# Queries and keys computed transposed, with the rotation partners written by ScalarE to the other 64 partitions

## What was changed

The product stage now takes a chunk of 512 tokens at a time. Queries and keys come out with the channels on the partitions: the weights are the stationary side, the tokens the moving one, one job of 12 matmuls with 512 columns for the queries and one for the keys. Values are computed as before, token tiles on the partitions, in matmuls of 128 columns, four tiles to a bank. The columns of the weights are reordered on the host so that the first elements of all rotation pairs lie on partitions 0 to 63 and the second ones on 64 to 127. ScalarE evicts the bank once straight and, in two instructions of 64 partitions, once with the two halves of the partitions exchanged. VectorE multiplies the one by the cosine, GpSimd the other by the signed sine; VectorE adds them. ScalarE takes the high half, VectorE the low half, and three DMAs a job put the halves on the rows where the scores read them. The transposes and their evictions are gone. Tables of cosine and sine are loaded by chunk (512 KB), the weights of a group have one buffer in place of two.

```diff
...
-        wg = sb("wg", [P, 2, 2, KC, GW], F16)
+        wg = sb("wg", [P, 2, KC, GW], F16)
         wp16 = sb("wp16", [P, 2, KC, C], F16)
         qk = sb("qk", [P, 2, 2, HG, T], F16)
         v32 = sb("v32", [P, 2, NT, HG * HS], F32)
         prob = sb("prob", [P, 3, 2, 2, QC], F32)
         psum2 = sb("psum2", [P, 2, 2, QC], F32)
         bc = sb("bc", [P, 6, C], F32)
-        bg = sb("bg", [P, 2, GW], F32)
-        cos_sb = sb("cos_sb", [P, NT, HS // 2], F32)
-        sin_sb = sb("sin_sb", [P, NT, HS], F32)
+        bv = sb("bv", [P, HG * HS], F32)
+        bqk = sb("bqk", [P, NG * 2], F32)
+        turn = sb("turn", [P, 2, 2, QC], F32)
...
-        ropeA = sb("ropeA", [P, 2, 2 * HG, HS], F32)
-        ropeB = sb("ropeB", [P, 2 * HG, HS], F32)
-        ropeR = qk32[:].rearrange("p s (h two) n -> p s h two n", two=2)
-        qk16 = sb("qk16", [P, 3, HG, 2 * R], F16)
+        xr = sb("xr", [P, 2, QC], F32)
+        xw = sb("xw", [P, 2, QC], F32)
+        half = sb("half", [P, 2, 2, QC], F16)
...
+            def load_turn(S):
+                if S >= 2:
+                    sp.wait_ge(turned, 2 * (S - 1))
+                c = S % NC_
+                sp.dma_start(turn[:, S % 2], rope[:, :, c * QC:(c + 1) * QC]).then_inc(turn_ld[S % 2], 16)
+            def stack_halves(G, c, kind):
+                j = job(G, c, kind)
+                sp.wait_ge(lo_done, j + 1)
+                for r, a in enumerate((0, 0, 1) if kind == 0 else (0, 1, 0)):
+                    sp.dma_start(qk[r * HS:(r + 1) * HS, G % 2, kind, :, c * QC:(c + 1) * QC],
+                                 half[:, kind, a, :]).then_inc(stack_dma[kind], 16)
+            def qkv(G, before):
+                for c in range(NC_):
+                    if c > 0:
+                        stack_halves(G, c - 1, 1)
+                    if G < NG * B - 1 or c < NC_ - 1:
+                        load_turn(NC_ * G + c + 1)
+                    if c == 0 and before is not None:
+                        maxima_rows(before, before % 2)
+                    stack_halves(G, c, 0)
+                stack_halves(G, NC_ - 1, 1)
...
-            def rope_tile(G, t):
-                N = NT * G + t
-                pool.wait_ge(qkv_evac, N + 1)
-                pool.wait_ge(rope_r, wait_value(N - 1))
-                pool.tensor_tensor(
-                    ropeA[:, t % 2].rearrange("p n (m two) -> p n m two", two=2),
-                    qk32[:, t % 3].rearrange("p n (m two) -> p n m two", two=2),
-                    cos_sb[:, t:t + 1, :].rearrange("p o (m one) -> p o m one", one=1).to_broadcast(
-                        [P, 2 * HG, HS // 2, 2]), ALU.mult).then_inc(rope_a, 1)
+            def sines(G, c, kind):
+                j = job(G, c, kind)
+                S = NC_ * G + c
+                pool.wait_ge(turn_ld[S % 2], 16 * (S // 2 + 1))
+                pool.wait_ge(x_evac, j + 1)
+                pool.tensor_tensor(xw[:, j % 2, :], xw[:, j % 2, :], turn[:, S % 2, 1, :], ALU.mult).then_inc(sin_done, 1)
...
-            def second_hi(G, t):
-                N = NT * G + t
-                act.wait_ge(rope_r, N + 1)
-                act.wait_ge(qk_tr, wait_value(N - 2))
-                act.copy(qk16[:, t % 3, :, HS:2 * HS], ropeR[:, t % 3, :, 0, :])
-                act.copy(qk16[:, t % 3, :, R + 2 * HS:R + 3 * HS], ropeR[:, t % 3, :, 1, :]).then_inc(hi2_done, 1)
-            def transposed(G, par, t):
-                act.wait_ge(qk_tr, NT * G + t + 1)
-                act.copy(qk[0:R, par, :, :, t * P:(t + 1) * P].rearrange("p two h q -> p (two h) q"),
-                         ps_tr[t % 2][0:R, :].rearrange("p (n q) -> p n q", q=P)).then_inc(tr_evac, 1)
-            def qkv(G, par):
-                for t in range(NT):
-                    if t < NT:
-                        second_hi(G, t)
-                    if t >= 3:
-                        transposed(G, par, t - 3)
+            def leave_qk(G, g, c, kind):
+                j = job(G, c, kind)
+                act.wait_ge(qk_mm, j + 1)
+                act.wait_ge(lo_done, wait_value(j - 1))
+                bias = bqk[:, 2 * g + kind:2 * g + kind + 1]
+                for lo in (0, P // 2):
+                    hi = P // 2 - lo
+                    act.activation(xw[lo:lo + P // 2, j % 2, :], ps_scores[kind][hi:hi + P // 2, :], ACT.Identity,
+                                   bias=bias[hi:hi + P // 2, :], scale=1.0 / W_SCALE)
+                act.activation(xr[:, j % 2, :], ps_scores[kind][:, :], ACT.Identity, bias=bias,
+                               scale=1.0 / W_SCALE).then_inc(x_evac, 1)
+            def high(G, c, kind):
+                j = job(G, c, kind)
+                act.wait_ge(turned, j + 1)
+                act.wait_ge(stack_dma[kind], 48 * (NC_ * G + c))
+                act.copy(half[:, kind, 0, :], xr[:, j % 2, :]).then_inc(hi_done, 1)
+            def qkv(G, g, before):
+                for c in range(NC_):
+                    leave_qk(G, g, c, 0)
+                    if c > 0:
+                        high(G, c - 1, 1)
+                    leave_qk(G, g, c, 1)
+                    if c == 0 and before is not None:
+                        maxima(before)
+                    high(G, c, 0)
+                high(G, NC_ - 1, 1)
...
-            def qkv(G, g, par):
-                for t in range(NT + 2):
-                    N = NT * G + t
-                    if t < NT:
-                        dve.wait_ge(qkv_mm, N + 1)
-                        dve.wait_ge(hi2_done, wait_value(N if t == 0 else N - 1))
-                        src = ps_scores[(t + SHIFT) % NBK][:, 0:GW].rearrange("p (h n) -> p h n", h=HG)
-                        bias = bg[:, par, :].rearrange("p (h n) -> p h n", h=HG)
-                        dve.scalar_tensor_tensor(qk32[:, t % 3].rearrange("p (h two) n -> p h (two n)", h=HG),
-                                                 src[:, :, 0:2 * HS], 1.0 / W_SCALE, bias[:, :, 0:2 * HS],
-                                                 ALU.mult, ALU.add)
-                        dve.scalar_tensor_tensor(v32[:, par, t, :].rearrange("p (h n) -> p h n", h=HG),
-                                                 src[:, :, 2 * HS:3 * HS], 1.0 / W_SCALE, bias[:, :, 2 * HS:3 * HS],
-                                                 ALU.mult, ALU.add).then_inc(qkv_evac, 1)
-                    if 1 <= t <= NT:
-                        dve.wait_ge(rope_a, N)
-                        dve.tensor_tensor(ropeR[:, (t - 1) % 3].rearrange("p h two n -> p (h two) n"),
-                                          ropeA[:, (t - 1) % 2], ropeB[:], ALU.add).then_inc(rope_r, 1)
-                    if t >= 2:
-                        u = (t - 2) % 3
-                        dve.tensor_tensor(qk16[:, u, :, 2 * HS:3 * HS], ropeR[:, u, :, 0, :], qk16[:, u, :, 0:HS],
-                                          ALU.subtract)
-                        dve.tensor_tensor(qk16[:, u, :, R + HS:R + 2 * HS], ropeR[:, u, :, 1, :],
-                                          qk16[:, u, :, R:R + HS], ALU.subtract).then_inc(lo_done, 1)
-                    dve.drain()
-                    if t < NT:
-                        swapped = qk32[:, t % 3].rearrange("p n (m two) -> p n m two", two=2)[:, :, :, ::-1]
-                        dve.tensor_tensor(ropeB[:].rearrange("p n (m two) -> p n m two", two=2), swapped,
-                                          sin_sb[:, t:t + 1, :].rearrange("p o (m two) -> p o m two", two=2).to_broadcast(
-                                              [P, 2 * HG, HS // 2, 2]), ALU.mult)
-                    if 1 <= t <= NT:
-                        u = (t - 1) % 3
-                        dve.wait_ge(qk_tr, wait_value(N - 3))
-                        dve.tensor_copy(qk16[:, u, :, :].rearrange("p h (two r) -> p h two r", two=2)[:, :, :, 0:HS],
-                                        ropeR[:, u])
-                    dve.drain()
+            def cosines(G, c, kind):
+                j = job(G, c, kind)
+                S = NC_ * G + c
+                dve.wait_ge(turn_ld[S % 2], 16 * (S // 2 + 1))
+                dve.wait_ge(x_evac, j + 1)
+                dve.tensor_tensor(xr[:, j % 2, :], xr[:, j % 2, :], turn[:, S % 2, 0, :], ALU.mult)
+            def turned_sum(G, c, kind):
+                j = job(G, c, kind)
+                dve.drain()
+                dve.wait_ge(sin_done, j + 1)
+                dve.tensor_tensor(xr[:, j % 2, :], xr[:, j % 2, :], xw[:, j % 2, :], ALU.add).then_inc(turned, 1)
+            def low(G, c, kind):
+                j = job(G, c, kind)
+                dve.wait_ge(hi_done, j + 1)
+                dve.tensor_tensor(half[:, kind, 1, :], xr[:, j % 2, :], half[:, kind, 0, :], ALU.subtract).then_inc(lo_done, 1)
+            def leave_v(G, c):
+                dve.wait_ge(v_mm, NC_ * G + c + 1)
+                bias = bv[:].rearrange("p (o n) -> p o n", o=1).to_broadcast([P, TPC, P])
+                dve.scalar_tensor_tensor(v32[:, G % 2, TPC * c:TPC * (c + 1), :],
```

(161 more changed lines are left out.)

29 lines of the change are left out of this document (9 added, 20 removed).

## What the kernel has to compute

```python
h = layernorm(x) * (1 + ca) + sa               # sa, ca, ga, sb, cb, gb from silu(c) @ w_mod
qkv = h @ W_qkv + b_qkv                        # per head 32 columns each of q, k, v
q, k = rope(q), rope(k)                        # r0 = x0*cos - x1*sin; r1 = x0*sin + x1*cos
att = softmax(causal(q @ k.T / sqrt(32)))
x = x + ga * ((att @ v) @ W_proj + b_proj)     # ga, gb with a magnitude of at least 0.25
h = layernorm(x) * (1 + cb) + sb
out = x + gb * (layernorm(h) * ln_g + ln_b)
```

## Baseline

| | |
|---|---|
| time, median of three | 3607.25 us |
| the profiled execution | 3609.68 us, span 3607.9 us |
| TensorE matmul busy | 3197.5 us (89%) |
| VectorE busy | 2930.5 us (81%) |
| ScalarE busy | 1782.1 us (49%) |
| GpSimd busy | 1709.2 us (47%) |
| mean granted clock of TensorE | 0.95 of full speed |
| chain that ended last | TensorE 40%, VectorE 36%, issue 10% |

### Profiler output for the unedited kernel

The page is one execution under the profiler, slowest core; times in us unless marked ns, Lnnn a source line. Parts: engine busy times, 40 slices in busy tenths (PEclk is TensorE's granted clock), DMA queues, the critical chain, the costliest instruction groups (busy, mean ns, idle before and its releaser), DMA issues.

```text
span 3607.9 us, 62003 instructions
## 1 busy us (share of the span) xinstructions
PE 3197.5 (89%) x22176; PEld 1257.6 (35%) x22176; DVE 2930.5 (81%) x5670; ACT 1782.1 (49%) x3667; POOL 1709.2 (47%) x1385
## 2 busy tenths in 40 slices
PE   3699999999999989989989999989888999999895
PEld 1324343424343332424234243333424334243221
DVE  4797777897778888898888888888888888888667
ACT  3306565555645454564535445465544545444452
POOL 2403435372526455373654636455463554626444
PEclk8759999999999999999999999999999999999897
DMA  6000000110011000110110000011001010001022
GB/s 215 11 12 4 14 11 7 36 36 16 10 39 42 24 24 27 32 40 21 42 53 22 27 30 30 27 33 37 26 30 44 30 36 22 27 19 36 19 91 73
DMA packets 112173, 124.03 MB, mean 34 GB/s; under 512 B 18277, under 2 KB 85093, under 8 KB 110709
## 3 DMA queue, kind: packets, MB, share of 16 engines
q1 hardware_dynamic: 111864, 120.07, 10.4%
HBM read 83.02 MB, written 36.50 MB: 33 GB/s over the span
## 4 chain that ended last, share of the span: by engine, by line
PE 40%; DVE 36%; issue 10%; DVEq 6%; POOLq 2%; ACT 2%; POOL 1%; DMA 0%; SPq 0%; ACTq 0%
DVE mpart L843 11%; PE ring L1082 10%; PE ps_out L1132 9%; PE ps_scores L1118 7%; PE ps_den L1149 4%; DVE qk L820 4%; PE ring L1104 3%; PE ps_den L1155 3%; DVE wk L887 3%; DVE ropeB L828 3%; DVE qk L806 3%; DVE dsum L859 2%; DVE qk L815 2%; PE ps_scores L1059 2%; DVE wk L885 2%
## 5 line engine op out<-in xcount | busy, mean ns | idle before, releaser
L674 ACT ACTIVATE prob<-ps_scores 128x512 f32<-128x512 f32 (+3 forms) x2560 | 1267.5, 538 | 1113.6 <-PE ps_scores L1121 544.4
L843 DVE TENSOR_REDUCE mpart<-ring 128x1 f32<-128x512 f32 (+3 forms) x2560 | 1401.6, 598 | 337.0 <-PE ring L1085 180.4
L482 POOL TENSOR_TENSOR psum<-prob 128x1024 f32<-128x1024 f32 x360 | 868.0, 2432 | 320.6 <-ACT prob L674 160.9
L1082 PE MATMUL ring<-qk 96*128 96x512 f16 (+3 forms) x2560 | 895.7, 370 | 121.7 <-DVE mpart L843 108.9
L1118 PE MATMUL ps_scores<-qk 98*128 98x512 f16 (+3 forms) x2560 | 880.6, 357 | 53.7 <-ACT prob L674 49.6
L1132 PE MATMUL ps_out<-prob,v 128*32 128x512 f32 (+3 forms) x5120 | 609.8, 549 | 4.1 <-ACT qk L634 4.1
L1082 PEld LDWEIGHTS ring<-qk 96*128 96x128 f16 x2560 | 240.4, 99 | 951.1 <-DVE mpart L843 710.1
L1059 PE MATMUL ps_scores<-wg,hT 128*128 128x384 f16 x3072 | 536.7, 327 | 21.4 <-issue 13.6
L464 POOL TENSOR_TENSOR ropeA<-qk,cos_sb 128x256 f32<-128x256 f32 x256 | 198.6, 776 | 741.7 <-DVE v L809 736.8
L1118 PEld LDWEIGHTS ps_scores<-qk 98*128 98x128 f16 x2560 | 249.3, 99 | 360.1 <-ACT prob L674 226.6
L1059 PEld LDWEIGHTS ps_scores<-wg,hT 128*128 128x128 f16 x3072 | 291.7, 98 | 198.1 <-issue 24.2
(11 more groups left out here) (127 smaller groups left out, 3142.4 us busy)
## 6 DMA issues: line engine op xcount, KB each, us to landing
xs<-in_L_attn_x_dram SPq DMA_DIRECT2D x124, 256.0 KB, 2.7
attn_out_T<-ot SPq DMA_DIRECT2D x63, 256.0 KB, 2.1
otin<-attn_out_T SPq DMA_DIRECT2D x30, 512.0 KB, 4.5
out_dram<-x SPq DMA_DIRECT2D x60, 256.0 KB, 2.1
wg<-w_qkv_halves SPq DMA_DIRECT2D x16, 768.0 KB, 5.2
qk<-in_L_wmod_dram SPq DMA_DIRECT2D x1, 6144.0 KB, 27.1
bc<-modulation SPq DMA_DIRECT2D x4, 1536.0 KB, 8.9
hT<-in_L_attn_W_qkv_dram SPq DMA_DIRECT2D x1, 3072.0 KB, 10.7
```

The costliest lines, as they stand in the source:

```text
L482: pool.tensor_tensor(psum2[:, p], prob[:, s % 3, p], prob[:, (s + 1) % 3, p], ALU.add).then_inc(pair_sum, 1)
L674: act.activation(prob[:, s % 3, p, h % 2, 0:w], ps_scores[(HG * s + h) % NBK][:, 0:w], ACT.Exp, scale=SCALE).then_inc(exp_done, 1)
L843: dve.tensor_reduce(mpart[:, h, qt, kc:kc + 1], ring[n % NBK][:, 0:w], AX.X, ALU.max).then_inc(ring_free, 1)
L1082: mm = pe.matmul(ring[n % NBK][:, 0:w], qk[0:R, par, 0, h, qt * P:(qt + 1) * P], qk[0:R, par, 1, h, kc * QC:kc * QC + w], start=True, stop ...
```

## Timing with the edit

Change in run time: -4.4%.

The changed kernel took 3446.76 us, median of four runs (3444.86 to 3451.16), against 3607.1 us: ratio 0.9555, 95% interval 0.9538 to 0.9571, so 160 us or 4.5% faster. The span of the profiled execution is 3443.1 us against 3607.9 us.

The account below looks back on a forecast made before the run. TensorE was taken to bound the product stage. Stages (16 x 8.7 us) and boundaries (15 x 3.5 us) summed to 190 us gained, less 20 us for semaphore delays and late table loads: 3437 us, range 3395 to 3500.

Parts of the forecast that it names:

- TensorE sets the pace, and the transposes are the rest: Product stage before: TensorE limits its 41 us; some 31 us are products, transposes and small gaps the remainder.
- The length of the new stage: Product stage after: 8.1 us a chunk on TensorE, 32.3 us a stage, 8.7 us less than before.
- The loop of the other engines: From an eviction over sum, high and low half back to the buffer: about 7.5 us, under TensorE's 8.1 a chunk.
- the boundary: From the last product to the first value product: that value product about 6.5 us after the stage, 3.5 us less, 15 times.
- that hold on the cosine passes: VectorE's cosine passes in the changed stage, held beside GpSimd's product: up to 1.55 us each.
- The margin of 20 us: Taken off the summed gain of 190 us for semaphore delays and late table loads.
- The way to a slower kernel: Loop, stacking transfers or table loads stretch a chunk to 12 us: 60 us more, 3670 us; slower had chance 0.05.

Follow-up runs that it names:

- the short cosine product: Kernel before with GpSimd's cosine product on 32 of 256 columns, the rest of its output zero; 3558.64 us, ratio 0.9856.

## Review

### Why the time came out inside the range while the reason given for it was wrong

**The main cause.** In the kernel before, VectorE paced the product stage, not TensorE: seven passes for every 128 tokens came round in 2.70 us. Taking seven of the eight transposes of a tile away left the stage at 40.8 us (41.1 before) and the kernel at 3620.9 us against 3610.2, slower. Taking away only what held one VectorE pass, GpSimd's product beside it (0.76 to 0.33 us), gave 3558.6 us with all transposes in place; both cuts together gave 3541.8, 68 us less. VectorE in the middle of a stage of the kernel before, from one eviction to the next:

```profile
480.13 0.42 DVE L806 SCALAR_TENSOR_TENSOR qk<-ps_scores,bg 128x256 f32<-128x256 f32 x1
...
481.00 0.76 DVE L820 TENSOR_TENSOR qk<-qk 128x128 f16<-128x128 f32 x1
481.68 0.28 DVE L822 TENSOR_TENSOR qk<-qk 128x128 f16<-128x128 f32 x1
...
482.83 0.42 DVE L806 SCALAR_TENSOR_TENSOR qk<-ps_scores,bg 128x256 f32<-128x256 f32 x1
```

The change gains since the same 512 tokens now need one eviction loop of 8.8 us in place of four rounds of 2.70 us, 10.8 us, while the transposes and their copies fall away too. The stage then runs at TensorE's pace, 32.5 us in place of 41.1, and the 16 stages are 137.4 of the 164.8 us that the span lost. What each part gave beyond the 68 us of the two cuts was not tested one by one.

**"TensorE sets the pace, and the transposes are the rest" was the step that failed.** It divided the 41 us of the stage into 31 us of matmuls and the remainder on the same engine, and took a remainder that was small for proof. The same trace had VectorE's own round: twelve matmuls and eight transposes start within 1.95 + 0.45 = 2.4 us, a VectorE round takes 2.70 us. The mean over the stage, 41 / 16 = 2.56 us, lies between the two because the first four tiles run ahead into free banks, some 2 us apart, while the last nine start 2.70 us apart; so it fits neither exactly. The profile page of the kernel before named the limit as well, in the chain that ended last:

```profile
DVE mpart L843 11%; PE ring L1082 10%; PE ps_out L1132 9%; PE ps_scores L1118 7%; PE ps_den L1149 4%; DVE qk L820 4%; PE ring L1104 3%; PE ps_den L1155 3%; DVE wk L887 3%; DVE ropeB L828 3%; DVE qk L806 3%; DVE dsum L859 2%; DVE qk L815 2%; PE ps_scores L1059 2%; DVE wk L885 2%
```

The product stage's VectorE lines (L820, L828, L806, L815) have 12% of the span there, its matmuls (L1059) 2%. TensorE's busy share of 89% hides this: the Trainium skill, in "Trainium Kernel Development and Optimization", section "Performance Expectations", calls matmul busy time a bad metric for how close a kernel is to roofline, because matmuls are pipelined. Here, too, it told little of the limit: with 7 of 8 transposes gone TensorE was still at 86% busy, at a time that had not fallen.

**The length of the new stage was right.** 24 matmuls of 512 columns at 0.215 us and 48 of 128 at 0.06 us gave 8.1 us a chunk and 32.3 us a stage; measured 32.5 on the mean. TensorE's own part of that is 31.7 us, the stage's length with the sine product cut short; the rest is waits. This priced the new limit from columns, and for that it did not matter what the old limit had been: 16 x 8.7 = 139 us forecast, 137.4 measured. In the changed kernel the transposes do count: with 32 a chunk put back on TensorE the stage took 38.9 us and the kernel 55 us more.

**The loop of the other engines was undersized, and this cost the boundary.** It was put at about 7.5 us, under TensorE's 8.1. One turn in the changed kernel, from one partner eviction of the keys to the next:

```profile
422.27 1.38 ACT L660 ACTIVATE xw<-ps_scores,bqk 64x512 f32<-64x512 f32 x2 [1.54 <-DVE half L849]
...
423.67 0.69 ACT L662 ACTIVATE xr<-ps_scores,bqk 128x512 f32<-128x512 f32 x1
...
424.46 0.69 DVE L838 TENSOR_TENSOR xr<-xr,turn 128x512 f32<-128x512 f32 x1 [0.91 <-ACT xr L662]
424.50 1.78 POOL L496 TENSOR_TENSOR xw<-xw,turn 128x512 f32<-128x512 f32 x1 [2.87 <-ACT xr L662]
425.07 1.75 DVE L849 TENSOR_TENSOR half<-xr,half 128x512 f16<-128x512 f32 x1
...
426.92 1.38 ACT L660 ACTIVATE xw<-ps_scores,bqk 64x512 f32<-64x512 f32 x2 [2.06 <-DVE half L849]
...
428.90 0.61 ACT L670 CAST half<-xr 128x512 f16<-128x512 f32 x1
429.14 1.27 POOL L496 TENSOR_TENSOR xw<-xw,turn 128x512 f32<-128x512 f32 x1 [2.87 <-ACT xr L662]
429.54 1.42 DVE L849 TENSOR_TENSOR half<-xr,half 128x512 f16<-128x512 f32 x1 [1.33 <-ACT half L670]
...
431.06 1.38 ACT L660 ACTIVATE xw<-ps_scores,bqk 64x512 f32<-64x512 f32 x2 [1.55 <-DVE half L849]
```

It is 431.06 - 422.27 = 8.8 us. Six of the eight ScalarE passes of a chunk take 0.69 us, not the 0.59 us of a plain copy, and it is the low half that stands beside GpSimd's product and takes 1.75 and 1.42 us instead of 0.69; the forecast had put that hold on the cosine passes. That a loop longer than TensorE's chunk left the stage nearly as forecast was luck: the forecast had counted on a shorter one. Banks let TensorE run ahead, so the stage itself shows only 0.8 us of it, but the last evictions come late, and TensorE stands still for 2.06 and 3.29 us at the first scores. With the sine product cut to 32 columns the kernel took 3398.8 us, with one partner pass in place of two 3402.0 us, against 3446.8: what this loop overran still costs the changed kernel about 45 us. The value product was forecast 6.5 us behind the stage and came 9.2 us behind it.

**The sum came out by terms that made up for each other.** The boundaries were to give 15 x 3.5 = 52 us; they gave 26, and the attention steps took 14 back (part of the boundary's gain is only that the value product now stands ahead of the last score products of its step; how much is not separated). The clock does not explain those 14 us: with the transposes put back only 338 us ran at 1.2 GHz, before the change 361, and the attention steps still took 2206.0 us against 2186.7. The row maxima of the first group gave 13 us that had not been priced; before, the last transposes of that first stage had waited 7.6 and 4.5 us ahead of them. The margin of 20 us took most of the rest: forecast 3437 us, measured 3447.

**The way to a slower kernel did not occur.** It wanted chunks of 12 us by late transfers. The table of the last chunk did come after the eviction in the stage from 407.4 us (3.3 us of GpSimd's idle time ended with it), but the queries had been evicted only 0.5 us before, and the stage kept its length of 32.5 us.

### What to carry to other kernels

Before an engine is called the limit of a stage, write down the round of every engine for one tile, from one instruction to the same one in the next tile; where two rounds are close, taking work off the shorter one gives nothing (here 11 us were lost), taking it off the longer one gives only the distance to the next (here 52 us), and a change pays in full only if it shortens all of them. The lines of the chain that ended last tell more of this than busy shares do. The new time of a stage can be priced well from the engine that will limit it, even with the old limit misread; what lies behind the stage has to be priced from the slowest loop, for its lateness is paid there. A VectorE pass with two inputs in SBUF that can fall beside a GpSimd product of the same size is priced with what is left of that product on top of its own time: here 0.76 us for one of 0.28, and 1.42 to 1.75 us for one of 0.69.

### What the runs showed of the hardware

- A VectorE pass with two SBUF inputs and a GpSimd product hold each other. The low half of 512 columns took 1.42 us when it started behind GpSimd's product (which then kept its 1.27 us), 0.69 us when alone; where VectorE had started first, GpSimd's product took 1.78 us and the next VectorE pass 1.75 us. Over the changed kernel the 98 low halves that started inside a GpSimd product took 1.62 us on the mean, the other 30 took 0.69. The Trainium skill, "GPSIMD Engine Reference", section "Specifications", says that GpSimd's SBUF interfaces are shared with VectorE, with contention for VectorE instructions with two SBUF inputs. The trace agrees.
- A ScalarE pass over 64 partitions costs what one over 128 does: 0.684 and 0.689 us for 512 columns. Exchanging the halves of the partitions therefore costs a whole further pass a job. The Trainium skill, "ScalarE: Activation LUTs", section "Rules for kernel authors", gives about 0.3 us an instruction and 0.83 ns an element; an estimate by it, with the 512 elements of a partition, is 0.73 us for either. The trace is a little below it.
- Less work on TensorE went with a lower clock. With seven of eight transposes gone, the granted clock of the 20 us behind a stage fell from 0.91 to 0.74, and the kernel was 11 us slower with fewer instructions. The same cut on top of the short cosine product took the time at 1.2 GHz from 333 to 422 us, and transposes put back into the changed kernel took it from 385 to 338 us (361 us in the kernel before). That these went together was seen three times; the clock was never changed apart from the work.
